# Two-bank maxima and exponentials, a latent layer by rows and an earlier input load in a four-layer decoder

**Trace summary.** The page is one execution under the profiler, slowest core; times in us unless marked ns, Lnnn a source line. Parts: engine busy times, 40 slices in busy tenths (PEclk is TensorE's granted clock), DMA queues, the critical chain, the costliest instruction groups (busy, mean ns, idle before and its releaser), DMA issues.

```text
span 5402.4 us, 131265 instructions
## 1 busy us (share of the span) xinstructions
PE 4678.8 (87%) x55657; PEld 3405.6 (63%) x55657; DVE 3461.3 (64%) x9345; ACT 2388.2 (44%) x4855; POOL 641.3 (12%) x713
## 2 busy tenths in 40 slices
PE   5667888899898989998989989889998989988787
PEld 4345666567666666776666666666676766666555
DVE  7754666755666676667676566767756676655654
ACT  3323444444535444444554444454445455443432
POOL 5550000010001001100010110000101010010000
PEclk7668899899999999999999999999999999999999
DMA  1131110012010001211100111010120101001001
GB/s 62 28 98 32 32 33 2 9 34 73 16 56 18 19 19 32 65 39 36 33 2 27 41 48 50 24 33 13 30 62 20 50 16 33 27 27 40 9 23 38
DMA packets 160340, 181.80 MB, mean 34 GB/s; under 512 B 62890, under 2 KB 90642, under 8 KB 158994
## 3 DMA queue, kind: packets, MB, share of 16 engines
q1 hardware_dynamic: 159762, 173.42, 10.8%
HBM read 162.52 MB, written 10.55 MB: 32 GB/s over the span
## 4 chain that ended last, share of the span: by engine, by line
PE 62%; DVE 15%; ACT 8%; issue 5%; DMA 1%; POOL 1%; SPq 1%; POOLq 0%; DVEq 0%; ACTq 0%
PE g_bank L2750 8%; PE g_bank L2765 8%; PE g_bank L1645 6%; PE g_bank L1617 5%; ACT g_keys_exps L1698 5%; PE g_bank L1668 5%; DVE g_tops L1720 4%; PE g_bank L2013 2%; PE g_bank L2003 2%; PE g_bank L1630 2%; PE g_bank L1451 1%; PE g_bank L1679 1%; PE g_bank L2096 1%; PE g_bank L2351 1%; PE g_bank L2332 1%
## 5 line engine op out<-in xcount | busy, mean ns | idle before, releaser
L1698 ACT ACTIVATE g_keys_exps<-g_bank 128x512 f32<-128x512 f32 (+1 forms) x1536 | 798.1, 596 | 606.0 <-PE g_bank L1645 605.2
L1720 DVE TENSOR_REDUCE g_tops<-g_bank 128x4 f32<-128x512 f32 (+1 forms) x1536 | 809.0, 575 | 347.9 <-PE g_bank L1617 345.2
L1430 POOL TENSOR_TENSOR g_rstd<-g_rstd,minus_half 128x4 f32<-128x4 f32 x224 | 226.5, 1011 | 4242.1 <-DVE g_rstd L1412 4235.6
L2765 PEld LDWEIGHTS g_bank<-region,g_keys_exps 128*128 128x128 f32 x4096 | 516.7, 192 | 153.8 <-issue 140.3
L2750 PE MATMUL g_bank<-g_xT,region 128*128 128x512 f32 x1024 | 551.8, 620 | 9.8 <-ACT g_keys_exps L2778 4.0
L2765 PE MATMUL g_bank<-region,g_keys_exps 128*128 128x128 f32 x4096 | 548.0, 278 | 6.3 <-DVE g_base L2797 5.5
L1645 PE MATMUL g_bank<-g_qa,g_keys_exps 32*77 32x128 f32 (+1 forms) x12288 | 458.7, 286 | 65.8 <-DVE g_o L1741 32.6
L1645 PEld LDWEIGHTS g_bank<-g_qa,g_keys_exps 32*77 32x77 f32 (+1 forms) x12288 | 381.8, 170 | 171.4 <-DVE g_o L1741 63.7
L1617 PE MATMUL g_bank<-g_keys_exps,g_qa 32*128 32x154 f32 (+1 forms) x6144 | 392.0, 366 | 96.8 <-ACT g_keys_exps L1698 81.5
L1668 PE MATMUL g_bank<-g_keys_exps,g_v 77*32 77x128 f32 (+1 forms) x12288 | 432.7, 284 | 46.5 <-DVE g_tops L1720 33.3
L1668 PEld LDWEIGHTS g_bank<-g_keys_exps,g_v 77*32 77x32 f32 (+1 forms) x12288 | 326.3, 113 | 158.2 <-DVE g_tops L1720 92.2
(11 more groups left out here) (377 smaller groups left out, 8405.0 us busy)
## 6 DMA issues: line engine op xcount, KB each, us to landing
region<-L_w_in SPq DMA_DIRECT2D x512, 256.0 KB, 2.9
region<-xT_in SPq DMA_DIRECT2D x16, 256.0 KB, 2.7
z_scratch<-m_z SPq DMA_DIRECT2D x4, 1024.0 KB, 5.0
g_oT_sc<-z_scratch SPq DMA_DIRECT2D x64, 64.0 KB, 2.4
g_xT<-xT_in SPq DMA_DIRECT2D x16, 256.0 KB, 3.2
g_o<-x_in SPq DMA_DIRECT2D x16, 256.0 KB, 3.4
out<-g_x SPq DMA_DIRECT2D x16, 256.0 KB, 2.3
setup_weights<-prepared_in SPq DMA_DIRECT2D x1, 2589.5 KB, 11.2
```

Of the source, the lines that this page charges most:

```text
L1430: e.tensor_tensor(g.rstd[:, :], g.rstd[:, :], g.s["minus_half"], ALU.pow).then_inc(*b.gpsimd(st + " rstd"))
L1698: e.activation(g.p[0:nk, r, :, :], bank[r][0:nk, :].rearrange("p (u q) -> p u q", u=4), ACT.Exp, scale=scale).then_inc(*b.scalar(f"{st} p ...
L1720: e.tensor_reduce(top_columns(g, r), src, AX, ALU.max).then_inc(*b.vector(f"{st} top {n} {r}"))
L2765: ins = e.matmul(bank[1][:, n * D:(n + 1) * D], g.gated_hid[:, x % 2, c, n * T:(n + 1) * T], weights.part(f"w2 {x}", c), start=c == n == 0 ...
```

**Starting point.**

| what | value |
|---|---|
| device time, median of 3 runs | 5395.16 us (5385.72 to 5404.15) |
| device time of the profiled execution | 5404.53 us |
| its span | 5402.4 us |
| TensorE busy (weight loads apart) | 4678.8 us, 87% |
| VectorE busy | 3461.3 us, 64% |
| ScalarE busy | 2388.2 us, 44% |
| GpSimd busy | 641.3 us, 12% |
| of the chain that ended last: TensorE, VectorE, ScalarE | 62%, 15%, 8% |

**Reference program.**

```python
def _L1_attn_ref(x, wq, wk_down, wv_down, wk_up, wv_up, wo):       # a1
    scale = HEAD_DIM ** (-0.5)
    q = (x @ wq).reshape(Bq, Tq, N_KV, N_REP, HEAD_DIM)            # 2 x 4 heads
    k_lat = (x @ wk_down).reshape(Bq, Tq, N_KV, D_LAT)             # 32 channels
    v_lat = (x @ wv_down).reshape(Bq, Tq, N_KV, D_LAT)
    k = jnp.einsum('bkhl,ld->bkhd', k_lat, wk_up)
    v = jnp.einsum('bkhl,ld->bkhd', v_lat, wv_up)
    scores = jnp.einsum('bqhrd,bkhd->bhrqk', q, k) * scale
    scores = jnp.where(causal, scores, jnp.finfo(scores.dtype).min)
    probs = jax.nn.softmax(scores, axis=-1)
    y = jnp.einsum('bhrqk,bkhd->bqhrd', probs, v)
    return y.reshape(Bq, Tq, N_HEADS * HEAD_DIM) @ wo
...
x = _layernorm(x + _L0_attn_ref(x, ...))    # rec
x = _layernorm(x + _L0_xattn_ref(...))      # x0, 77 keys of a context
x = _layernorm(x + _L0_ffn_ref(x, ...))     # f0
x = _layernorm(x + _L1_attn_ref(x, ...))    # a1
...                                         # x1 f1 a2 x2 f2 a3 x3 f3
```

**Modification.** Five things change. In every sixteen-head attention one VectorE instruction takes the maxima of two banks and one ScalarE instruction the exponentials of two, in place of one each. The latent layer takes its maxima over two banks, negated, and they are the bias of exponentials of 128 columns each, eight for a sequence, which also add up their rows; VectorE inverts the sums, GpSimd multiplies, TensorE turns the probabilities, VectorE copies them from PSUM, and ScalarE copies the outputs. It takes a second pair of banks for its scores, and the next sequence's scores are issued before the current one's turning. Its keys come from one projection, and the matmuls with ones are gone. The next batch's input is loaded into half of the query tile once the last attention's shifted scores are done. The interleaving strings and the order of the pairs are new.

```diff
 # Group
+        self.first_xT = self.qa[:, 1, :, :]
 # attention_scalar
-        for r in range(4):
+        for k in range(2):
             e.wait_ge(*b.tensor[f"{st} shifted {n}"])
-            e.activation(g.p[0:nk, r, :, :], bank[r][0:nk, :].rearrange("p (u q) -> p u q", u=4), ACT.Exp, scale=scale
-                         ).then_inc(*b.scalar(f"{st} p {n} {r}"))
+            e.activation(g.p[0:nk, 2 * k:2 * k + 2, :, :].rearrange("p g u q -> p (g u q)"),
+                         b.pair[st][k][0:nk, :, :].rearrange("p r c -> p (r c)"), ACT.Exp, scale=scale
+                         ).then_inc(*b.scalar(f"{st} p {n} {k}"))
 # attention_vector
-        for r in range(4):
-            src = bank[r][:, 0:4 * nk].rearrange("p (t i k) -> p t i k", t=2, i=2)
+        for k in range(2):
+            src = b.pair[st][k][:, :, 0:4 * nk].rearrange("p r (t i k) -> p r t i k", t=2, i=2)
             e.wait_ge(*b.tensor[f"{st} scores {n}"])
-            e.tensor_reduce(top_columns(g, r), src, AX, ALU.max).then_inc(*b.vector(f"{st} top {n} {r}"))
+            e.tensor_reduce(top_columns(g, k), src, AX, ALU.max).then_inc(*b.vector(f"{st} top {n} {k}"))
 # attention_tensor
         if n > 1:
-            e.wait_ge(*b.vector[f"{st} top {n} 1"])
             yield from by_tokens(e, b, st, n - 2)
-        e.wait_ge(*b.vector[f"{st} top {n} 3"])
+        e.wait_ge(*b.vector[f"{st} top {n} 1"])
 # recurrent_tensor
-        ins = e.matmul(bank[0][:, n * D:(n + 1) * D], g.xT[:, n, :], g.s["rec_vo"][:, :], start=True, stop=True)
+        ins = e.matmul(bank[0][:, n * D:(n + 1) * D], g.first_xT[:, n, :], g.s["rec_vo"][:, :], start=True, stop=True)
...
 # latent_tensor
+    take_banks(e, b, "a1", (1,))
+    e.wait_ge(*b.vector["a1 k"])
+    yield from latent_scores_tensor(e, b, 0)
...
     for n in range(SEQS):
+        if n + 1 < SEQS:
+            e.wait_ge(*b.scalar[f"a1 e {n} 1"])
+            yield from latent_scores_tensor(e, b, n + 1)
...
-        for kv in range(KV):
-            for h in range(HQ):
-                ins = e.matmul(bank[0][32 * h:32 * h + 32, (KV + kv) * T:(KV + kv + 1) * T], g.k["ones"],
-                               g.lat_p[:, 4 * (h % 2) + 2 * (h // 2) + kv, :], start=True, stop=True)
 # latent_scalar
     for n in range(SEQS):
+        e.wait_ge(*b.vector[f"a1 top {n}"])
+        if n > 1:
+            e.wait_ge(*b.tensor[f"a1 turned {n - 2} 1"])
         for kv in range(KV):
             for h in range(HQ):
+                j = HQ * kv + h
+                ins = e.activation(g.lat_e[n % 2][:, j, :], bank[2 + kv][:, h * T:(h + 1) * T], ACT.Exp,
+                                   bias=g.small[:, 40 + j:41 + j], accum_out=g.lat_total[n % 2][:, j:j + 1])
+            ins.then_inc(*b.scalar(f"a1 e {n} {kv}"))
+            yield
+        if n:
+            yield from latent_outputs_scalar(e, b, n - 1)
 # latent_gpsimd, new
+            e.wait_ge(*b.vector[f"a1 inverse {n}"])
+            e.tensor_tensor(g.lat_e[n % 2][:, own, :], g.lat_e[n % 2][:, own, :], over(g.lat_inverse[n % 2][:, own], 2, T),
+                            ALU.mult).then_inc(*b.gpsimd(f"a1 probs {n} {kv}"))
 # latent_vector
+            e.tensor_reduce(g.small[:, 40:48].rearrange("p (v h) -> p v h", v=KV),
+                            b.pair["a1"][1][:, :, :].rearrange("p v (h k) -> p v h k", h=HQ), AX, ALU.max, negate=True
+                            ).then_inc(*b.vector(f"a1 top {n}"))
...
+                e.tensor_copy(g.lat_p[:, HQ * kv:HQ * kv + HQ, :], seqs(bank[kv][:, :])).then_inc(*b.vector(f"a1 p {n - 1} {kv}"))
...
+            e.reciprocal(g.lat_inverse[n % 2], g.lat_total[n % 2]).then_inc(*b.vector(f"a1 inverse {n}"))
 # loads_sync
     if b.turn:
+        e.wait_ge(*b.tensor.before(f"f3 shifted {SEQS - 1}"))
+    e.dma_start(g.first_xT, seqs(dram["xT"][:, first * T:(first + SEQS) * T])).then_inc(g.arrived["xT"], 16)
+    yield
+    if b.turn:
         e.wait_ge(*b.tensor.before("f3 y"))
     for blk in range(NBLK):
         e.dma_start(g.oT[:, :, cols_of(blk)], dram["z"][:, blk, at, :]).then_inc(g.arrived["z"], 16)
-    yield
-    if b.turn:
-        e.wait_ge(*b.tensor.before(f"f3 hidden {EXPERTS * HC - 1}"))
-    e.dma_start(g.xT, seqs(dram["xT"][:, first * T:(first + SEQS) * T])).then_inc(g.arrived["xT"], 16)
     yield
```

More of the change, by code:

```diff
@@ new lines @@
+    "gpsimd": (
+        "00110012210220112020000100001011111111202222221222010201001100201011021100120102101100000022020121001000"
+        "10100120120120222100011111111100022202122020102100102221222222210110100020112002111120200000000022211112"
+        "10122021102202111011111110000222221200122001001212222222221011002010010120112121020000000002221121111012"
+        "20212020210111111111000222220120201021000122212222222101100010201102012112102000000000222111012112120122"
+        "02210011111111100022202122002012101002222212222121100002010110202111210002000000022221102202220020000002"
+        "00200000"),
@@ L466 @@
+    "11000003231223121121122123120010200320010312121303212120002323122201010023110121031000120022120112111100"
+    "23120003222100221312000311102323122201222303021010112121002013131200002122022101000000220100011301012300"
+    "2301220223230300")
 BATCH = {
@@ L589 @@
     "gpsimd": (
-        "rec masks|rec base|key mask|rec rstd|x0 base|x0 rstd|f0 rstd|a1 rstd|x1 rstd|f1 rstd|a2 rstd|x2 base|"
[2 rows of a table added]
         "x2 rstd|f2 rstd|a3 q|a3 keys|a3 base|a3 rstd|x3 rstd|f3 x shifted|f3 mid rstd|f3 mid gain|f3 mid shift|"
@@ L1304, in __init__ @@
         self.y = (self.o, self.base)
-        self.lat_q, self.lat_k = self.qa, scratch[:, 0:1024].rearrange("p (v n k) -> p v n k", v=KV, n=SEQS)
-        self.lat_sc, self.lat_p = [scratch[:, at:at + 1024].rearrange("p (j q) -> p j q", j=8) for at in (1024, 2048)]
-        self.lat_oT = scratch[:, 3072:4096].rearrange("p (n v q) -> p n v q", n=SEQS, v=KV)
+        self.lat_q, self.lat_k = self.qa, seqs(scratch[:, 0:512])
+        self.lat_e = [scratch[:, at:at + 1024].rearrange("p (j k) -> p j k", j=8) for at in (512, 1536)]
+        self.lat_p = scratch[:, 2560:3584].rearrange("p (j q) -> p j q", j=8)
+        self.lat_oT = [part.rearrange("p (v q) -> p v q", v=KV) for part in
+                       (scratch[:, 3584:3840], scratch[:, 3840:4096], self.oT_sc[:, 0:256], self.oT_sc[:, 256:512])]
         self.lat_v = self.sc[:, 256:512].rearrange("p (n v l) -> p n v l", n=SEQS, v=KV)
+        self.lat_total, self.lat_inverse = [[small[:, at + 8 * i:at + 8 * i + 8] for i in range(2)] for at in (176, 192)]
         self.wide_h = scratch[:, 0:1408].rearrange("p (n f) -> p n f", n=SEQS)
@@ L1330, in __init__ @@
         self.turn, self.g, self.index = turn, group, index
-        self.bank, self.pair_of = {}, {}
+        self.bank, self.pair, self.pair_of = {}, {}, {}
         for engine in ENGINES[:4]:
@@ L1353, in give_banks @@
         b, st, i = coming[int(n)].pop()
-        b.bank[st] = b.bank.get(st, ()) + pairs[int(k)]
+        b.pair[st] = b.pair.get(st, ()) + (pairs[int(k)],)
+        b.bank[st] = b.bank.get(st, ()) + tuple(pairs[int(k)][:, i, :] for i in range(2))
         b.pair_of[st, i], had[int(k)] = had[int(k)], (b, *LAST_READ[st][i])
@@ L1648, in attention_tensor @@
         yield
+    e.wait_ge(*b.scalar[f"{st} p {SEQS - 1} 0"])
+    yield from by_tokens(e, b, st, SEQS - 2)
     e.wait_ge(*b.scalar[f"{st} p {SEQS - 1} 1"])
-    yield from by_tokens(e, b, st, SEQS - 2)
-    e.wait_ge(*b.scalar[f"{st} p {SEQS - 1} 3"])
     yield from weighted_values(e, b, st, SEQS - 1, nk)
@@ L2060, in routed_vector, with latent_scores_tensor @@
     yield from finish_vector(e, b, "f0", seqs(b.bank["f0"][0][:, :]), g.x[:, :, :])
+def latent_scores_tensor(e, b, n):
+    g, bank, s = b.g, b.bank["a1"], b.g.s
+    for i in range(2):
+        e.matmul(seqs(bank[2 + i][:, :]), s["ident4"][:, 0, :], over(s["causal"][:, :], 1, 4), start=True, stop=False)
+    for pair in range(2):
+        if pair:
+            e.wait_ge(*b.tensor[f"a1 scores {n} 0"])
+        for t in range(2):
+            for kv in range(KV):
+                rows = slice(64 * pair + 32 * kv, 64 * pair + 32 * kv + 32)
+                at = (2 * pair + t) * T
+                ins = e.matmul(bank[2 + kv][:, at:at + T], g.lat_q[rows, t, n, :], g.lat_k[rows, n, :],
+                               start=False, stop=pair == 1 and t == 1)
+        ins.then_inc(*b.tensor(f"a1 scores {n} {pair}"))
+        yield
 def latent_tensor(e, b):
@@ L2068, in latent_tensor @@
     e.wait_ge(*b.scalar["f0 xT"])
-    for kv in range(KV):
-        e.matmul(bank[kv][:, :], s["a1_q"][:, kv, :], g.xT, start=True, stop=True).then_inc(*b.tensor(f"a1 q {kv}"))
+    for t in range(2):
+        e.matmul(bank[t][:, :], s["a1_q"][:, t, :], g.xT, start=True, stop=True).then_inc(*b.tensor(f"a1 q {t}"))
         yield
-    for kv in range(KV):
-        e.wait_ge(*b.scalar[f"a1 q {kv}"])
-        e.matmul(bank[kv][:, :], s["a1_k"][:, kv, :], g.xT, start=True, stop=True).then_inc(*b.tensor(f"a1 k {kv}"))
```

(147 more changed lines are left out.)

400 lines of the change are left out of this document (189 added, 211 removed), and 132 rows, old and new, of the table BATCH.

**After the run.** Change in run time: -0.49%.

The changed kernel takes 5375.47 us (median of 18 runs, 5353.29 to 5391.33), the kernel before 5401.60 us (18 runs, 5385.72 to 5420.35). The ratio is 0.9951, with a 95% interval of 0.9938 to 0.9965: 26 us or half a per cent less, clear of the interval though small, where 102 us were forecast. The profiled execution of the changed kernel has a span of 5378.0 us at a mean granted clock of 0.933; that of before had 5402.4 us at 0.944.

The account below looks back on a forecast made before the run. TensorE was taken to bound the kernel after the opening, busy 904 of 1000 us in a middle stretch. The terms 57 + 30 + 15 + 10 - 10 = 102 us off 5395 gave 5293 us, range 5215 to 5385.

Parts of the forecast that it names:

- 45 us of TensorE waits: TensorE waits: 30 us off for the input, 15 for joined calls, 10 in the latent layer, against 10 for short exponentials.
- Work that goes, 57 us: Latent layer: column sums by matmuls with ones, 40.5 us, and one of two key projections, 16.5 us, go; other matmuls unchanged.
- The input's wait, 30 us: A batch's first product waits 36.4 us for input; loading after the last attention reads its queries saves about 30 us.
- Joined calls, 15 us: Sixteen-head attentions: two calls fewer per sequence save about 0.2 us, but the first maxima come later; 15 us off.
- The latent layer's own chain, +10 and -10 us: No VectorE subtraction or division, next scores beneath exponentials: 10 us off; 512 short exponentials and second bank pair: 10 us on.
- The strongest way to the other side: Short exponentials and second bank pair delay other groups; scores' wait goes 75 to 225 us, ending about 5443; slower: 0.13.

**Why the prediction was right in direction and wrong in size.**

The kernel became faster, as forecast, and 5375 us lies inside the range of 5215 to 5385 us. But the gain is 26 us and not 102. The sum was 57 us of TensorE work and 45 us of TensorE waits. In the profiled executions, 24 us apart, TensorE's busy time fell by 11 us (4678.8 to 4667.4) and its idle time by 13 us (723.6 to 710.6). So there are two main causes: the matmuls that stayed took some 46 us longer, as more of them ran at the lower of the clock's two levels (1.2 GHz for 2.4), for which the sum had no term; and the waits that went, 36 us for the input and 25 us in the latent layer, were largely replaced by others, 83 us more for maxima, divided outputs and normalized rows. What the new order wins in the opening it gives back at the end, where the last batch runs alone at a clock of 0.61 to 0.76.

**Work that goes, 57 us: the work went, but the rest ran slower.** It was to count in full, since TensorE is busy for nine tenths of the middle. That much holds: with 896 of the latent layer's matmuls left out, with 1024 put back and with 3072 added, TensorE's idle time stayed at 706 to 711 us and the span followed its busy time. What failed is that the other matmuls were taken to last as long as before. By the records of matmuls and clock in the two traces, 445 us of TensorE's busy time lay at the lower clock before and 535 us after: 17 us less up to 600 us, 50 us more up to 4800 us, 58 us more behind that. As 32 matmuls that take 1.17 us at the upper level take 2.09 us at the lower, 90 us more at the lower level cost an estimated 40 to 45 us, close to the 46 us that are missing from the 57. The runs agree: 5343.57, 5371.77 and 5427.52 us, 84 us for 113 us of work in their traces, of which the last 57 us cost 56 us at nearly the same clock, while the first 1024 matmuls, 40 us, cost nothing as the mean clock rose from 0.935 to 0.9405. Why the changed kernel has the lowest clock of the four is open: between 600 and 4800 us its trace has 277 us of busy time at the lower level, and those with matmuls left out or added have 209 to 218 us, in the same order of work.

**The input's wait, 30 us: nothing.** The premise was wrong: the load does not start long before the last expert layer ends. It is issued 1.7 us after the previous store in the changed kernel, because the same queue issues both in turn; it only moved ahead of four other loads. With the load behind them again the kernel took 5376.23 us, for 5375.47, and TensorE waited for it 8.0 us in all, where it had waited 36.4 us before the change. What hid the wait is then the new order, which has other groups' matmuls in front of that product; no run puts the old order back to show it. And TensorE's idle time between 600 and 4800 us did not become shorter in sum, 418 us for 417: the waits for maxima, divided outputs and normalized rows grew by 44, 17 and 22 us.

**Joined calls, 15 us: nothing from the maxima.** The doubt that the weighted values must wait for the first half of the maxima was right as a mechanism: that wait went from 26.4 to 70.5 us. It cost nothing, though. With the maxima taken bank by bank again it was 27.0 us, the wait one step later went from 46.6 to 82.9 us, and the time was 5378.28 us. The exponentials were not taken apart by a run. Two joined ones take 1.94 us where four took 2.06, so 0.12 us are saved where 0.2 us were assumed, and the scores' wait for them, 76.2 us for 75.0, shows no gain.

**The latent layer's own chain, +10 and -10 us.** No run separates it. In the traces TensorE's idle time before all matmuls of this layer fell from 36 to 11 us, more than the 10 us taken, but TensorE's idle time in all fell by 13 us only. The strongest way to the other side, that 512 short exponentials hold up the other groups until the wait for exponentials triples, did not come: that wait was 76.2 us for 75.0, although each short exponential costs 380 ns and 220 ns more for its sum, 600 ns where 490 were assumed.

**What the sum lacked: the order itself.** It had no term for the opening and none for the end. By the shares of TensorE instructions the changed kernel is 39 us ahead at 600 us, where a third group starts near 390 us (before near 550 us), 22 us more come in the middle, and 37 us are lost after 4800 us. The fifteenth batch is stored 47 us earlier than before, the sixteenth and last 24 us. The opening and the middle are read from the traces alone. The loss at the end was tested: the other batch's experts, which before filled TensorE's waits in the last attention, are over by then; TensorE waits up to 2.5 us between the steps of that attention, its granted clock is 0.61, and 32 matmuls take 2.09 us for 1.17. With matmuls that nobody reads in those waits the clock was 1.00 and the kernel took 5357.87 us, 18 us less. The Trainium skill, TensorE: Matmul & The Clock Gate, "HAM oscillation — how this bites in real kernels", tells of a kernel in which waits for data between bursts of matmuls send TensorE back to its lower clock. This trace agrees, with waits for other engines in their place (0.61 before, 1.00 after the waits were filled).

**The clock as a whole.** The median of the mean granted clock is 0.942 and 0.9435 in two sets of runs of the kernel before, and 0.935 after. Within the changed kernel's 18 runs the time follows it: five runs at 0.931 took 5385 to 5391 us, three at 0.938 took 5353 to 5357 us, about 4.7 us for a thousandth. If the same slope held between the kernels, the lower clock would account for 33 to 40 us of the missing gain. That is an estimate, of the size of the 40 to 45 us from the two traces. What brought the clock down is shown for the end alone; in the middle it is open.

**What to carry to other kernels.**

When several chains are interleaved on one engine in a fixed order, price a removed wait or matmul by putting it back alone, and look first at what became of the engine's busy and idle time as a whole: here 57 us of matmuls went and busy time fell by 11, and a shorter wait was replaced by another of like size at the next step. Price a burst of matmuls by a trace of the shorter burst and not in proportion: seven of eight left out saved 16 us of 42. Look at how the chains end: a last chain that runs alone leaves waits, and the waits lower TensorE's clock as well, so two chains that end together may cost less than one that ends alone. (Shown here is the gain from filling the waits; no run ends the chains together.) When a load is to start earlier, look at what stands before it in its queue, not only at the condition that it waits for.

**What was not expected of the hardware.**

Added matmuls made a kernel faster: about a hundred in the last batch's waits took TensorE's granted clock from 0.61 to 1.00 for 80 us and the time from 5375.47 to 5357.87 us. Added or removed matmuls also change how long the others take: with 1024 more, 40.2 us of work, TensorE's busy time rose by 2.5 us, while its idle time fell by 5. An exponential that also sums its row is two instructions on ScalarE, 380 and 220 ns for 128 columns. Runs of one program on one core differ in their granted clock, 0.931 to 0.938, and with it in time by up to 38 us, so a difference of that size between single runs says nothing about the kernel.
